# Two routing passes of a transformer layer: ScalarE splits the attention output at another place in its round, and the first pass gathers from the input and a table of four numbers per token

## The chip, the cores and the metric

One core of one Trainium2 chip runs the kernel. The metric is device time in microseconds of one execution; the median of the runs shown is what a change is compared by. Engines are named as the profile names them: PE is TensorE, PEld its weight load, DVE is VectorE, ACT is ScalarE, POOL is GpSimd, SP is SyncE. A name like SPq or POOLq is the queue of DMA-issuing and register instructions of that engine.

## The reference

The input x has 8 sequences of 1,024 tokens of 512 numbers (8,192 tokens). The layer is "macaron": half a feed-forward, attention, half a feed-forward.

```
x = x + 0.5 * ffn(layernorm(x), router_w, Wa, Wb)
x = x + attn(layernorm(x), w_q, w_k, w_v, w_o)
x = x + 0.5 * ffn(layernorm(x), router_w, Wa, Wb)

ffn:  logits = x / norm(x) @ router_w                   (8 experts)
      the two best experts of each token, weights = softmax over these two
      out = sum over the two of weight * (x @ Wa[e] @ Wb[e])   (512 -> 128 -> 512)
attn: 16 heads of 32, rope, causal softmax; w_q, w_k, w_v, w_o are made ternary
      by groups of 128 before use
```

## The kernel before, in words

The function `build` calls `feed_forward` (first pass, x to x1), `attention_phase` (x1 to `att`, without the product with w_o), and `feed_forward` again (second pass, x1 and `att` to the output). Each `feed_forward` has three phases, and in each phase every engine runs its own written-out list of instructions that meet at semaphores. No scheduler reorders anything: what stands first in an engine's list runs first, and an instruction that waits holds back all that stand behind it on that engine.

**Routing (`route_phase`).** The tokens are taken in 16 blocks of 512 (`nblocks`), each block as four tiles of 128 tokens (`TT`). For block n:

- SP loads the block of x (`load_x`, 1 MB, three buffers, L180), and stores it into a scratch tensor `x_rows` (L222). A row of `x_rows` is 516 numbers: the 512 of x and four more that the ranking phase fills in. In the first pass the stored block is the loaded one unchanged (SP waits for its load, then copies it out); in the second pass it is x plus the attention's output product.
- In the second pass only (`with_o`): SP loads a block `y` of the attention output (`load_y`, 1 MB, two buffers, L201). ACT makes its high part (`y_hi`, four casts, L330), POOL the rest (`split_y`, four subtractions, L270), PE multiplies both with w_o in 48 matmuls of 512 columns (`residual`, L471 to L473), and DVE adds each quarter to x (L378) and takes its statistics.
- ACT takes roots (`roots`, L298 and L299), DVE makes the scales of the block (`scales`, L399 to L411), ACT writes the normalised rows (`normalise`, four instructions, L308), PE turns them (`turn_x`, L482), ACT copies them back (`x_turned`, L317), PE multiplies with the router's weights (`logits`, L491) and sums the parts (`turn_logits`, L499).
- Beside that, the expert weights are loaded in eight pieces of 512 KB and split into high and low parts (`load_piece` L185, `weights_hi` L293 on ACT, `weights_lo` on POOL), in blocks 0 to 7.
- In the first pass only (`ternary`): one 256 KB piece of the attention weights for each block is loaded (`load_raw`, L190), reduced and thresholded on DVE (`signs`, from L423), combined on POOL, turned on PE, split and stored (`store_parts`, 512 KB, L195).

The order on PE is `residual(n+1)`, `logits(n-1)`, `turn_x(n)`, `turn_logits(n-1)`. The order on ACT in round n is

```
                normalise(n)
                if n >= 1:
                    logits_copy(n - 1)
                ...
                x_turned(n)
                if with_o and n + 2 < nblocks:
                    y_hi(n + 2)
                if n + 1 < nblocks:
                    roots(n + 1)
```

SP's list in round n is: store block n, `load_piece(n)`, `load_y(n+2)`, `load_x(n+3)` (which waits for the store of block n and for `normalise(n)`), `load_raw(n+1)`, `store_parts(n-2)`.

**Ranking (`rank_phase`).** Almost all on DVE: each token gets its place in a list that is sorted by pairs of experts. The four numbers of a token (mean, reciprocal deviation, the two weights) are made in the tile `aux` and stored by SP into the last four columns of `x_rows` (L629).

**Experts (`expert_phase`).** 91 tiles of 128 tokens that share a pair of experts. POOL issues an indirect DMA that gathers a tile's rows of 516 numbers (`gather`, L860, six buffers), and one that scatters a finished tile (`scatter`, L867). POOL's list is: six gathers, then for each tile t a scatter of tile t-6 and the gather of tile t. Both wait for DVE's last step on tile t-6 (`add_out`, L946). DVE normalises a gathered tile (L920) from the four numbers that stand in the row.

Of the kernel before, what the change touches and what calls it, by code (L numbers as in the profile page):

```python
# [15 lines left out]
P = 128  # L16
D = 512
# [50 lines left out]
def route_phase(nc, psum, tag, s, x_src, xs, w_router, w_a, w_b, raw_src=None, parts_dst=None, y_src=None,  # L68
# [9 lines left out]
    with ExitStack() as ctx:  # L78
# [90 lines left out]
        x_out = xs.rearrange("(n j p) d -> n p j d", p=P, j=TT)  # L169
# [5 lines left out]
        def _(sp):  # L175
            def load_x(n):
                if n >= XB:
                    sp.wait_ge(x_stored[n % XB], 16 * (n // XB))
                    sp.wait_ge(xn_ready, n - XB + 1)
                sp.dma_start(x[:, n % XB], x_in[n]).then_inc(x_loaded[n % XB], 16)  # L180
# [36 lines left out]
            for n in range(nblocks):  # L217
                if with_o:
                    sp.wait_ge(x_summed, TT * (n + 1))
                else:  # L220
                    sp.wait_ge(x_loaded[n % XB], 16 * (n // XB + 1))
                sp.dma_start(x_out[n][:, :, 0:D], x[:, n % XB]).then_inc(x_stored[n % XB], 16)  # L222
# [13 lines left out]
            for i in range(XB):  # L236
                sp.wait_ge(x_stored[i], 16 * len(range(i, nblocks, XB)))
# [52 lines left out]
        def _(act):  # L290
# [52 lines left out]
            for n in range(nblocks):  # L343
                normalise(n)
# [7 lines left out]
                if with_o and n + 2 < nblocks:  # L352
                    y_hi(n + 2)
# [109 lines left out]
        def _(pe):  # L463
# [49 lines left out]
            pe.wait_ge(wr_loaded, 16)  # L513
            if with_o:
                pe.wait_ge(wo_loaded, 16)
                residual(0)
            for n in range(nblocks):
# [15 lines left out]
def rank_phase(nc, psum, tag, s, xs):  # L533
# [7 lines left out]
    with ExitStack() as ctx:  # L541
# [85 lines left out]
        def _(sp):  # L627
            sp.wait_ge(aux_ready, 1)
            sp.dma_start(xs.rearrange("(j p) d -> p j d", p=P)[:, :, D:ROW], aux[:]).then_inc(aux_stored, 16)  # L629
# [175 lines left out]
def expert_phase(nc, psum, tag, s, xs, x_dst):  # L805
# [7 lines left out]
    with ExitStack() as ctx:  # L813
# [42 lines left out]
        def _(pool):  # L856
            def gather(t):
                if t >= XG:
                    pool.wait_ge(o_added, t - XG + 1)
                nc.gpsimd.indirect_dma_start(  # L860
                    out=xg[:, t % XG], out_offset=None, in_=xs,
                    in_offset=bass.IndirectOffsetOnAxis(ap=s.idx[:, t:t + 1].bitcast(U32), axis=0),
                    bounds_check=s.n * P - 1, oob_is_err=False).then_inc(xg_loaded[t % XG], 16)
# [50 lines left out]
        def _(dve):  # L914
            def normalise(t):
                dve.wait_ge(xg_loaded[t % XG], 16 * (t // XG + 1))
# [120 lines left out]
def feed_forward(nc, psum, tag, x_src, xs, x_dst, a, **more):  # L1037

    with ExitStack() as ctx:
# [6 lines left out]
        rank_phase(nc, psum, f"{tag}_rank", s, xs)  # L1046
        expert_phase(nc, psum, f"{tag}_expert", s, xs, x_dst)
# [695 lines left out]
def build(nc, a, out):  # L1743
# [9 lines left out]
    xs = scratch("x_rows", [tokens, ROW], F32)  # L1753
    att = scratch("att", [D, tokens], F32)
# [3 lines left out]
    with nc.psum_tensor("banks", [P, 8, D], F32) as psum:  # L1758
        feed_forward(nc, psum, "ffn1", x, xs, x1, a, raw_src=a["w_qkvo"], parts_dst=parts)
# [21 lines left out]
```

## Time and profile before

| | us |
|---|---|
| median of 3 runs | 3573.95 (3571.01 to 3576.66) |
| the profiled execution, its own time | 3578.91 |
| span of the profiled execution | 3576.9 |
| first pass: routing, ranking, experts | 0 to 194, to 250, to about 638 |
| attention | about 638 to 2754 |
| second pass: routing, ranking, experts | 2754 to 3134, to 3191, to the end |

| | PE | PEld | DVE | ACT | POOL |
|---|---|---|---|---|---|
| busy share of the span | 87% | 59% | 61% | 40% | 32% |

The busy share is an average over seven stages with different limits; the rows below are taken stage by stage. The profile's own page gives the DMA queue of SP 345 MB and that of POOL 67 MB.

### The profile page before, as it was taken

The page shows a single profiled execution, that of the slowest core. Times are in us where ns is not written, and L with a number is a line of the kernel's source. Part 1 is how long each engine was busy: PE and PEld are TensorE (multiplying, and loading weights), DVE is VectorE, ACT ScalarE, POOL GpSimd, SP SyncE. Part 2 cuts the span into 40 slices and gives each one's busy share as a digit, 9 for nine tenths or more (in the row PEclk, how much of TensorE's full clock was granted, in tenths as well). Part 3 has the DMA queues.
Part 4 walks back from the last instruction along what each step waited for, and adds up shares of the span by engine and source line. Part 5 has one row for each costly group of instructions (what it writes and reads, how often), then busy time and mean ns, then how long its engine had stood idle before and what let it go on. Part 6 is the DMA issues. An engine that isn't in the chain of part 4 may idle for free. (4 is left out here: it accounts for less than half of the span.)

```text
span 3576.9 us, 54303 instructions
## 1 busy us (share of the span) xinstructions
PE 3102.8 (87%) x18906; PEld 2097.5 (59%) x18906; DVE 2191.0 (61%) x5507; ACT 1435.5 (40%) x3160; POOL 1137.8 (32%) x1174
## 2 busy tenths in 40 slices
PE   4639999689999999999999999999986777749998
PEld 3428888455555555655555555555543655638887
DVE  6776666476656666567476576576452444376665
ACT  5523333134435344354354444445343333313333
POOL 4325554223223223222222223223222232125554
PEclk7769999889999999999999999999998878869999
DMA  8723331444443533534435335344342544223331
GB/s 280 267 33 100 106 103 60 159 131 123 117 125 95 150 93 90 159 87 121 127 91 142 106 95 137 106 113 118 89 101 83 177 155 141 92 29 103 104 108 42
DMA packets 195910, 416.75 MB, mean 117 GB/s; under 512 B 39718, under 2 KB 48934, under 8 KB 195648
## 3 DMA queue, kind: packets, MB, share of 16 engines
q1 hardware_dynamic: 164992, 345.31, 33.0%
q0 software_dynamic: 29120, 67.45, 6.0%
q8 instruction: 161, 2.64, 0.3%
q10 hardware_dynamic: 1536, 0.53, 0.1%
q14 instruction: 101, 0.83, 0.1%
HBM read 267.27 MB, written 173.80 MB: 123 GB/s over the span
## 5 line engine op out<-in xcount | busy, mean ns | idle before, releaser
L1390 ACT ACTIVATE att_probs<-banks 128x512 f32<-128x512 f32 (+3 forms) x1536 | 675.2, 500 | 717.3 <-PE banks L1645 713.2
L1497 DVE CUSTOM_DVE_ANT_0 banks<-banks,att_hide_k 128x128 f32<-128x128 f32 (+3 forms) x1024 | 491.7, 502 | 447.8 <-PE banks L1615 445.3
L1615 PE MATMUL banks<-att_ks,att_qs 96*128 96x512 f32 (+3 forms) x1536 | 569.0, 405 | 49.4 <-DVE att_mxp L1497 34.7
L1645 PE MATMUL banks<-att_qs,att_ks 97*128 97x512 f32 (+3 forms) x1536 | 535.1, 378 | 52.5 <-DMA att_qs<-att_mrow 24.6
L1320 POOL TENSOR_SCALAR_AFFINE_SELECT att_probs<-att_probs 128x512 f32<-128x512 f32 x256 | 162.4, 634 | 1142.5 <-ACT att_probs L1390 1142.5
L1615 PEld LDWEIGHTS banks<-att_ks,att_qs 96*128 96x128 f32 x1536 | 287.2, 192 | 405.6 <-DVE att_mxp L1497 204.3
L1500 DVE TENSOR_REDUCE att_mxp<-banks 128x1 f32<-128x512 f32 x512 | 349.9, 683 | 92.0 <-PE banks L1615 91.6
L1645 PEld LDWEIGHTS banks<-att_qs,att_ks 97*128 97x128 f32 x1536 | 289.9, 194 | 164.9 <-ACT att_probs L1390 78.0
L1666 PE MATMUL banks<-att_probs,att_v 128*32 128x512 f32 (+3 forms) x3072 | 347.4, 525 | 0.0
L1666 PE MATMUL banks<-att_probs,att_ones 128*32 128x512 f32 (+3 forms) x3072 | 331.6, 504 | 0.0
L933 DVE SCALAR_TENSOR_TENSOR ffn_expert_hs<-banks,ffn_xg,ffn_expert_hc 128x128 f32<-128x128 f32 x364 | 111.4, 347 | 230.4 <-ACT ffn_expert_hc L894 230.3
L1516 DVE RECIPROCAL att_den<-att_den 128x128 f32<-128x128 f32 x256 | 228.9, 926 | 35.8 <-ACT att_den L1397 35.8
L860 POOL DMA_INDIRECT ffn_xg<-x_rows,ffn_idx x182 | 187.4, 1030 | 153.2 <-SPq L813 94.9
L894 ACT ACTIVATE ffn_expert_hc<-banks,ffn_xg 128x128 f32<-128x128 f32 x364 | 113.7, 363 | 289.2 <-PE banks L999 289.2
L992 PE MATMUL banks<-ffn_wa,ffn_expert_xh 128*128 x1456 | 219.7, 294 | 1.5 <-ACT ffn_expert_xh L887 1.5
L1603 PE MATMUL banks<-att_xh,att_wqk 128*128 128x512 f32 x512 | 208.5, 407 | 2.5 <-DVE att_xl L1475 1.8
L471 PE MATMUL banks<-ffn_route_wo,ffn_route_yh 128*128 128x512 f32 x256 | 117.1, 457 | 107.2 <-POOL ffn_route_yl L270 85.3
L999 PE MATMUL banks<-ffn_wa,ffn_expert_xl 128*128 x1456 | 187.3, 272 | 19.1 <-issue 19.1
L1605 PE MATMUL banks<-att_xh,att_wqk 128*128 128x512 f32 x512 | 202.9, 396 | 0.0
L1604 PE MATMUL banks<-att_xl,att_wqk 128*128 128x512 f32 x512 | 202.8, 396 | 0.0
L1666 PEld LDWEIGHTS banks<-att_probs,att_ones 128*32 128x32 f32 x3072 | 102.6, 114 | 166.0 <-issue 155.0
L999 PEld LDWEIGHTS banks<-ffn_wa,ffn_expert_xl 128*128 128x128 f32 x1456 | 180.0, 193 | 23.0 <-issue 23.0
(217 smaller groups left out, 5611.1 us busy)
## 6 DMA issues: line engine op xcount, KB each, us to landing
att_qs<-rope_tmp SPq DMA_DIRECT2D x96, 512.0 KB, 6.9
att_ks<-rope_tmp SPq DMA_DIRECT2D x96, 512.0 KB, 13.4
ffn_route_x<-x SPq DMA_DIRECT2D x32, 1024.0 KB, 6.8
x_rows<-ffn_route_x SPq DMA_DIRECT2D x32, 1024.0 KB, 5.8
att_wqk<-weight_parts SPq DMA_DIRECT2D x32, 1024.0 KB, 5.8
rope_tmp<-att_roped_hi SPq DMA_DIRECT2D x64, 512.0 KB, 3.0
rope_tmp<-att_ra SPq DMA_DIRECT2D x64, 512.0 KB, 3.0
att_xt<-x SPq DMA_DIRECT2D x16, 1024.0 KB, 9.0
```

The costliest lines, as they stand in the source:

```text
L992: nc.tensor.matmul(bank[:, 2 * e * RANK:2 * (e + 1) * RANK], xh[:, t % 2, k], wa[:, bass.ds(off[e] + k * 2 * RANK, 2 * RANK)], start=e == ...
L999: mm = nc.tensor.matmul(bank[:, 2 * e * RANK:(2 * e + 1) * RANK], xl[:, t % 2, k], wa[:, bass.ds(off[e] + k * 2 * RANK, RANK)], start=Fals ...
L1390: nc.scalar.activation(probs[:, t % 2, h, first:QB], s_bank[n % RING][:, first:QB], ACT.Exp, scale=SCALE).then_inc(exp_done, 1)
L1497: nc.vector.tensor_tensor_reduce(out=bank, in0=bank, in1=hide_k[:, QB - (k1 - k0):], scale=1.0, scalar=-BIG, op0=ALU.add, op1=ALU.max, acc ...
L1500: nc.vector.tensor_reduce(out, bank, AX.X, ALU.max).then_inc(mx_read, 1)
L1516: ins = nc.vector.reciprocal(den[:, j, q], den[:, j, q])
L1603: nc.tensor.matmul(bank, wqk[:, r, 0, k], xh[:, k, t], start=k == 0, stop=False)
L1604: nc.tensor.matmul(bank, wqk[:, r, 0, k], xl[:, k, t], start=False, stop=False)
L1605: mm = nc.tensor.matmul(bank, wqk[:, r, 1, k], xh[:, k, t], start=False, stop=k == KT - 1)
L1615: nc.tensor.matmul(w_bank[c % RING][:, 0:k1 - k0], qs[0:3 * HD, u.g % 2, h, i * P:(i + 1) * P], ks[0:3 * HD, u.g % 2, h, k0:k1], start=Tru ...
L1645: nc.tensor.matmul(s_bank[n % RING][:, first:QB], ks[0:3 * HD + 1, u.g % 2, h, kt * P:(kt + 1) * P], qs[0:3 * HD + 1, u.g % 2, h, qb * QB ...
L1666: mm = nc.tensor.matmul(bank[rows, first:QB], w, probs[:, t % 2, h, first:QB], start=opening, stop=kt == (qb + 1) * QB // P - 1, skip_grou ...
```

## The change

In the second pass, ACT's `y_hi(n+2)` moves from behind `x_turned(n)` to the head of round n, ahead of `normalise(n)`; and PE waits for the router's weights behind `residual(0)` instead of ahead of it. In the first pass, x is no longer copied to `x_rows`: the experts gather 512 numbers of a token from the input itself and four from a table `x_aux` of 8,192 rows of four, which is two indirect DMAs for each tile where there was one. The second pass still builds and gathers rows of 516.

```diff
@@ SP, routing
             def load_x(n):
                 if n >= XB:
-                    sp.wait_ge(x_stored[n % XB], 16 * (n // XB))
+                    if with_o:
+                        sp.wait_ge(x_stored[n % XB], 16 * (n // XB))
                     sp.wait_ge(xn_ready, n - XB + 1)
...
                 if with_o:
                     sp.wait_ge(x_summed, TT * (n + 1))
-                else:
-                    sp.wait_ge(x_loaded[n % XB], 16 * (n // XB + 1))
-                sp.dma_start(x_out[n][:, :, 0:D], x[:, n % XB]).then_inc(x_stored[n % XB], 16)
+                    sp.dma_start(x_out[n][:, :, 0:D], x[:, n % XB]).then_inc(x_stored[n % XB], 16)
@@ ACT, routing
             for n in range(nblocks):
+                if with_o and n + 2 < nblocks:
+                    y_hi(n + 2)
                 normalise(n)
...
                 x_turned(n)
-                if with_o and n + 2 < nblocks:
-                    y_hi(n + 2)
                 if n + 1 < nblocks:
                     roots(n + 1)
@@ PE, routing
-            pe.wait_ge(wr_loaded, 16)
             if with_o:
                 pe.wait_ge(wo_loaded, 16)
                 residual(0)
+            pe.wait_ge(wr_loaded, 16)
@@ SP, ranking
-            sp.dma_start(xs.rearrange("(j p) d -> p j d", p=P)[:, :, D:ROW], aux[:]).then_inc(aux_stored, 16)
+            sp.dma_start(aux_dst.rearrange("(j p) d -> p j d", p=P), aux[:]).then_inc(aux_stored, 16)
@@ POOL, experts
-                nc.gpsimd.indirect_dma_start(
-                    out=xg[:, t % XG], out_offset=None, in_=xs,
-                    in_offset=bass.IndirectOffsetOnAxis(ap=s.idx[:, t:t + 1].bitcast(U32), axis=0),
-                    bounds_check=s.n * P - 1, oob_is_err=False).then_inc(xg_loaded[t % XG], 16)
+                for src, cols in row_parts:
+                    nc.gpsimd.indirect_dma_start(
+                        out=xg[:, t % XG, cols], out_offset=None, in_=src,
+                        in_offset=bass.IndirectOffsetOnAxis(ap=s.idx[:, t:t + 1].bitcast(U32), axis=0),
+                        bounds_check=s.n * P - 1, oob_is_err=False).then_inc(xg_loaded[t % XG], 16)
@@ DVE, experts
-                dve.wait_ge(xg_loaded[t % XG], 16 * (t // XG + 1))
+                dve.wait_ge(xg_loaded[t % XG], 16 * len(row_parts) * (t // XG + 1))
@@ build
+    aux = scratch("x_aux", [tokens, ROW - D], F32)
...
-        feed_forward(nc, psum, "ffn1", x, xs, x1, a, raw_src=a["w_qkvo"], parts_dst=parts)
+        feed_forward(nc, psum, "ffn1", x, None, aux, [(x, slice(0, D)), (aux, slice(D, ROW))], x1, a, raw_src=a["w_qkvo"], parts_dst=parts)
...
-        feed_forward(nc, psum, "ffn2", x1, xs, y, a, y_src=att, wo_src=parts[3 * NG:])
+        feed_forward(nc, psum, "ffn2", x1, xs, xs[:, D:ROW], [(xs, slice(0, ROW))], y, a, y_src=att, wo_src=parts[3 * NG:])
```

Two rounds of ACT's list in the second pass, before:

```order
L298 ACTIVATE ffn_route_root<-ffn_mv,ffn_route_eps_col 128x4
L299 ACTIVATE ffn_route_root<-ffn_mv,ffn_route_zero_col 128x4
L308 ACTIVATE ffn_route_xn<-ffn_route_x,ffn_route_shift,ffn_rstd 128x512 x4
L323 COPY ffn_route_lg<-banks 128x512
L293 CAST ffn_wa<-ffn_route_stage 128x8x128
L317 COPY ffn_route_xt<-banks 128x512 x4
L330 CAST ffn_route_yh<-ffn_route_yt 128x512 x4
```

and the same stretch with the change:

```order
L298 ACTIVATE ffn_route_root<-ffn_mv,ffn_route_eps_col 128x4
L299 ACTIVATE ffn_route_root<-ffn_mv,ffn_route_zero_col 128x4
L330 CAST ffn_route_yh<-ffn_route_yt 128x512 x4
L308 ACTIVATE ffn_route_xn<-ffn_route_x,ffn_route_shift,ffn_rstd 128x512 x4
L323 COPY ffn_route_lg<-banks 128x512
L293 CAST ffn_wa<-ffn_route_stage 128x8x128
L317 COPY ffn_route_xt<-banks 128x512 x4
```

The four casts of L330 now stand between the roots and the normalisation, for the same block n+2 as before.

The start of POOL's list in the first pass's experts, before (`ffn_xg` is the tile of gathered rows, `ffn_expert_res` a finished tile):

```order
L860 DMA ffn_xg<-x_rows,ffn_idx 128x516 x6
L867 DMA x<-ffn_expert_res,ffn_idx 8192x512
L860 DMA ffn_xg<-x_rows,ffn_idx 128x516
L867 DMA x<-ffn_expert_res,ffn_idx 8192x512
L860 DMA ffn_xg<-x_rows,ffn_idx 128x516
```

and the steady stretch of the same list with the change:

```order
L868 DMA x<-ffn_expert_res,ffn_idx 8192x512
L861 DMA ffn_xg<-x,ffn_idx 128x512
L861 DMA ffn_xg<-x_aux,ffn_idx 128x4
L868 DMA x<-ffn_expert_res,ffn_idx 8192x512
L861 DMA ffn_xg<-x,ffn_idx 128x512
L861 DMA ffn_xg<-x_aux,ffn_idx 128x4
```

POOL issues three indirect DMAs for each tile instead of two.

## Rows read from the trace of the kernel before

**Rows 1.** Three windows: columns are busy us of PE, PEld, DVE, ACT, POOL, clock, DMA share, GB/s
```profile
0.00:194.00 194.00, 110.23 (x576) 78.80 (x576) 135.33 (x496) 111.06 (x201) 80.98 (x70) 0.74 0.78 260
250.00:620.00 370.00, 354.68 (x2514) 323.62 (x2515) 240.51 (x538) 133.11 (x360) 183.01 (x179) 0.98 0.30 93
2754.00:3134.00 380.00, 276.13 (x1280) 216.91 (x1280) 161.63 (x352) 136.87 (x249) 99.00 (x82) 0.81 0.45 150
```
**Rows 2.** Waits, second pass's routing: us in total, times, longest us
```profile
PE banks L471 <- POOL ffn_route_yl L270: 85.3, 14, 6.4
```
**Rows 3.** Timeline, one round of the second pass's routing: start us, us, instruction, idle before
```profile
2989.74 0.80 PE L471 MATMUL banks<-ffn_route_wo,ffn_route_yh 128*128 128x512 f32 x1 [5.61 <-POOL ffn_route_yl L270]
...
3002.22 1.06 PE L491 MATMUL banks<-ffn_route_xt,ffn_route_wr 128*32 128x512 f32 x8
...
3003.45 0.51 SPq L201 DMA_DIRECT2D ffn_route_yt<-att  x1
...
3005.02 0.96 PE L499 MATMUL banks<-ffn_route_fold,ffn_route_lg 128*128 128x8 f32 x8
3005.87 2.20 ACT L330 CAST ffn_route_yh<-ffn_route_yt 128x512 fp32r<-128x512 f32 x4
3006.60 4.92 POOL L270 TENSOR_TENSOR ffn_route_yl<-ffn_route_yt,ffn_route_yh 128x512 fp32r<-128x512 f32 x4 [16.92 <-ACT ffn_route_yh L330]
...
3011.58 0.80 PE L471 MATMUL banks<-ffn_route_wo,ffn_route_yh 128*128 128x512 f32 x1 [5.60 <-POOL ffn_route_yl L270]
...
3011.98 2.93 ACT L308 ACTIVATE ffn_route_xn<-ffn_route_x,ffn_route_shift,ffn_rstd 128x512 f32<-128x512 f32 x4 [3.52 <-DVE ffn_route_shift L406]
```
**Rows 4.** Two windows of PE's matmuls with w_o, columns as in rows 1
```profile
2993.20:3001.90 8.70, 8.70 (x41) 7.18 (x39) 3.28 (x5) 0.00 (x0) 0.00 (x0) 1.00 0.37 122
...
3012.00:3016.00 4.00, 4.00 (x10) 3.09 (x10) 0.37 (x3) 2.91 (x4) 0.00 (x0) 0.50 0.00 0
```
**Rows 5.** Line L201, the 16 loads of y in the second pass: issue to landing
```profile
DMA to landing us min/median/max: 5.7/8.4/13.8
```
**Rows 6.** Timeline: the second pass's opening, and PE's last start of L471 after a wait
```profile
2760.78 4.92 POOL L270 TENSOR_TENSOR ffn_route_yl<-ffn_route_yt,ffn_route_yh 128x512 fp32r<-128x512 f32 x4 [4.51 <-ACT ffn_route_yh L330]
...
2768.23 0.77 PE L471 MATMUL banks<-ffn_route_wo,ffn_route_yh 128*128 128x512 f32 x1 [21.91 <-DMA ffn_route_wr<-router_w]
...
3102.73 0.80 PE L471 MATMUL banks<-ffn_route_wo,ffn_route_yh 128*128 128x512 f32 x1 [5.61 <-POOL ffn_route_yl L270]
```
**Rows 7.** Waits, first pass's routing, of DVE, ACT and SP's queue
```profile
DVE ffn_route_sums L423 <- DMA ffn_route_raw<-w_qkvo: 18.3, 10, 4.0
...
ACT ffn_wb L293 <- DMA ffn_route_stage<-w_b: 12.9, 4, 4.1
...
SPq L180 <- DMA x_rows<-ffn_route_x: 35.2, 12, 5.6
```
**Rows 8.** Timeline, DVE in the first pass's routing: the start of rounds 0, 14 and 15
```profile
11.41 0.18 DVE L399 RECIPROCAL ffn_route_inv<-ffn_route_root 128x4 f32<-128x4 f32 x1 [1.90 <-ACT ffn_route_root L299]
...
171.09 0.17 DVE L399 RECIPROCAL ffn_route_inv<-ffn_route_root 128x4 f32<-128x4 f32 x1
...
179.72 0.17 DVE L399 RECIPROCAL ffn_route_inv<-ffn_route_root 128x4 f32<-128x4 f32 x1
```
**Rows 9.** Timeline, POOL in the first pass's experts, one tile and the next scatter
```profile
402.20 1.02 POOL L867 DMA_INDIRECT x<-ffn_expert_res,ffn_idx  x1 [1.52 <-DVE ffn_expert_res L946]
...
403.52 1.03 POOL L860 DMA_INDIRECT ffn_xg<-x_rows,ffn_idx  x1 [0.30 <-issue]
...
406.07 1.02 POOL L867 DMA_INDIRECT x<-ffn_expert_res,ffn_idx  x1 [1.53 <-DVE ffn_expert_res L946]
```
**Rows 10.** Lines L920 and L860, 300 to 590 us: duration ns min/median/max; landing of L860
```profile
L920 DVE TENSOR_SCALAR ffn_expert_xn<-ffn_xg x72: 534/539/543, 303.3 to 588.2; 128x512 f32<-128x512 f32 x72
...
L860 POOL DMA_INDIRECT ffn_xg<-x_rows,ffn_idx x73: 1026/1026/1108, 299.4 to 588.1; - x73
...
DMA to landing us min/median/max: 2.1/3.4/4.3
```

More of the change, by code:

```diff
@@ L168, in route_phase @@
         x_in = x_src.rearrange("(n j p) d -> n p j d", p=P, j=TT)
-        x_out = xs.rearrange("(n j p) d -> n p j d", p=P, j=TT)
+        x_out = xs.rearrange("(n j p) d -> n p j d", p=P, j=TT) if with_o else None
         y_in = y_src.rearrange("(c p) (n t) -> n p c t", p=P, t=TB) if with_o else None
@@ L235, in _ @@
                 store_parts(nblocks - 1)
-            for i in range(XB):
-                sp.wait_ge(x_stored[i], 16 * len(range(i, nblocks, XB)))
+            if with_o:
+                for i in range(XB):
+                    sp.wait_ge(x_stored[i], 16 * len(range(i, nblocks, XB)))
             if ternary:
@@ L530, in _, with rank_phase @@
             turn_logits(nblocks - 1)
-def rank_phase(nc, psum, tag, s, xs):
+def rank_phase(nc, psum, tag, s, aux_dst):
     n, tiles = s.n, s.tiles
@@ L802, in _, with expert_phase @@
             mm.then_inc(ids_found, 1)
-def expert_phase(nc, psum, tag, s, xs, x_dst):
+def expert_phase(nc, psum, tag, s, row_parts, x_dst):
     tiles = s.tiles
@@ L1034, in _, with feed_forward @@
             output(tiles - 1, last)
-def feed_forward(nc, psum, tag, x_src, xs, x_dst, a, **more):
+def feed_forward(nc, psum, tag, x_src, xs, aux_dst, row_parts, x_dst, a, **more):
     with ExitStack() as ctx:
@@ L1045, in feed_forward @@
         s.keep_gathered(keep)
-        rank_phase(nc, psum, f"{tag}_rank", s, xs)
-        expert_phase(nc, psum, f"{tag}_expert", s, xs, x_dst)
+        rank_phase(nc, psum, f"{tag}_rank", s, aux_dst)
+        expert_phase(nc, psum, f"{tag}_expert", s, row_parts, x_dst)
         nc.clear_and_free_semaphores(s.sems)
```

## The prediction
> **What bounds the kernel now.** I read the windows by stage first, since the change touches three stages only [rows 1]. The first routing moves 260 GB/s with the DMA engines 0.78 busy, while no engine is busy more than 70% of it (DVE 135 of 194 us). The first pass's experts have PE busy 355 of 370 us at a clock of 0.98: PE sets the pace. In the second routing nothing looks full: PE 276 of 380 us, granted clock 0.81 on average.
>
> Then the waits of that routing. PE stood 85.3 us, in 14 rounds, for POOL's low parts of y [rows 2]. The timeline of one round shows the chain [rows 3]: PE starts the matmuls with w_o at 2989.74, ends them about 3002.2, spends 3.8 us on the router (to 5.98), and stands until 3011.58. Meanwhile ACT splits y (L330, from 3005.87) only after its copies of the turned rows, POOL follows for 4.92 us, and PE starts when POOL ends. A round took 21.84 us here, and (3102.73 - 2768.23) / 15 = 22.3 us on average [rows 6]. The gap costs twice: the matmuls behind it run at the low one of the two clock levels (10 started in 4.0 us at 0.50) until the clock comes back (41 in 8.70 us at 1.00) [rows 4]. That is 1.2 against 2.4 GHz.
>
> **Part 1, y split at the head of ACT's round.** Nothing is added: the same four casts, the same DMAs. The high parts of block n+2 need y loaded and PE finished with block n; the latter is old by then. So the load decides. SP issues it 1.2 us after PE's last w_o matmul of block n (3003.45 against 3002.2), and it lands in 5.7 to 13.8, median 8.4 us [rows 3, 5]. Counted from that end of `residual(n)` (0): y there at 1.2 + 8.4 = 9.6, casts 2.20 to 11.8, normalisation 2.93 to 14.7 [rows 3]. PE meanwhile does its router part of the block before (3.8), then `residual(n+1)` to 14.8 and `logits` to about 15.9, and only then wants the normalised rows. 14.7 is earlier than 15.9: the wait that the move puts ahead of the normalisation is hidden, with 1.2 us to spare. Behind it ACT holds the logits copy, a weight piece and the copies; PE's `turn_x` waits for it, and SP's next load of x, which three buffers cover. POOL's 4.92 us start at about 10.3 and end at 15.2, while PE wants them for `residual(n+2)` at 14.8 + 3.8 = 18.6: also hidden.
>
> So PE runs without a gap: 48 matmuls at 0.22 us (between 8.70/41 and a little more, since a window counts cut instructions) are 10.6 to 10.9 us, plus 3.8, plus a step of 0.1: 14.5 to 14.8 us a round. I take 15.1, for rounds in which y is late (the first eight carry a piece of weights ahead of y). If y is late by d in every round, only half of d shows, because block n+2 starts later too: two rounds = 20.2 + (time from residual's end to landing). With the median, 9.6, this is 14.9; with the longest, 15.0, it is 17.6.
>
> The opening: PE's first matmul waited for the router's weights at 2768.23, while POOL had finished at 2760.78 + 4.92 = 2765.7 [rows 6]. The moved wait gives between 0 (w_o's own load, not shown, may be as late) and 2.5; I take 2. Then the cost: in round 0 `normalise(0)` now waits for y(2), with no round in hand. Blocks 0 and 1 take about 13 + 11 us, but `turn_x(0)` comes at about 15 + 1 + 8.4 + 2.2 + 2.9 = 29.5, and `residual(2)` about 33 us after the start, with a cold clock (+2). Sum: 2766 + 33 + 2 + 13 x 15.1 = 2997 for the start of the last `residual`, against 3102.7: 105.4. Its own matmuls no longer start cold: 1 us more gained. **Second routing: -106 us**, from -112 (14.8 a round) to -72 (17.6).
>
> **Part 2, no copy in the first routing.** 16 stores of 1 MB go, a third of the stage's bytes, and with them SP's 35.2 us of waiting for a store before it loads x again [rows 7]. Behind that wait stand the loads of the attention weights (DVE waited 18.3 us for them) and of the pieces (ACT 12.9 us for the four of w_b alone). Fifteen rounds took 179.72 - 11.41 = 168.3 us, 11.2 each; the one round in which nothing was late took 179.72 - 171.09 = 8.63 [rows 8]. That is DVE's own length and the floor: at most 168.3 - 15 x 8.63 = 38.9 us. I don't take it: in the first eight rounds ACT has a weight piece as well and POOL blocks DVE's small steps, so I put 9.8 us there and 9.1 after, 8 x 9.8 + 7 x 9.1 = 142. **-26 us**, from -10 (only half the 18.3) to -38. SP's 16 issues of 0.4 us hide nothing.
>
> **Part 3, two gathers for a tile.** POOL's pitch is scatter to gather 403.52 - 402.20 = 1.32 us, and a tile takes PE 406.07 - 402.20 = 3.87 [rows 9]. No row shows a gather of 16 bytes for each of 128 rows. Bounds: 0.3, the gap that issuing alone costs; and 1.32 for a gather like the others; I take the upper one, since the number of rows is the same. Three then need 1.32 + 1.33 + 1.30 = 3.95 us, 0.08 more than a tile: POOL falls behind by 0.08 x 85 = 7 us over the stage. The six buffers give slack: a gather issued at 407.4 lands by 410.8 (3.4 us) [rows 10], and DVE reads that tile two tiles later, about 415: 4.4 us, less 1.3 for the second gather. Shown: 7 - 3 = 4 us at the end, and 1.3 at the start, where the first tile waits for both. **+5 us**, from +1 to +12. DVE's wait counts to 32 and has nothing behind it that isn't late with it. The table's store is as many 16-byte pieces as before, beside a ranking that lasts 56 us [rows 1]: 0. Attention, the second ranking and the second experts are unchanged: 0.
>
> **Sum.** -106 - 26 + 5 = -127. On the profiled execution 3578.9 - 127 = 3452; this execution is 5 us above the median of 3573.95, so the forecast is **3447 us**.
>
> **Rivals.**
> *A, y's load sets the pace.* With 3 MB for each 15 us instead of 22.3, landings come nearer the 13.8 end [rows 5]. The round is 17.6: 13 x 2.5 = 33 us lost, 3480. For it: at 260 GB/s loads were late in the first routing. Against: 3.1 MB / 15.1 us is 210, and y shares the queue with one store.
> *B, POOL sets the pace of the first experts.* If DVE's normalisation (0.54 us) keeps POOL out for its length, a tile takes 3.95 + 0.54 = 4.49: 91 x 0.62 = 56 us, less 3 of slack and the 5 counted, 3495. The durations speak against it [rows 10]: 73 gathers took 1026 ns at the median while the normalisation, which starts 0.1 us after them, kept 534 to 543. The Trainium skill (SBUF — State Buffer, Who interferes with whom) says that a VectorE instruction in a two-port mode and a GpSimd one exclude each other for the whole instruction, descriptor writing included; by that rule this rival would be the case, and the trace does not show such blocking here.
> *C, the copy was hidden anyway.* DMA leaves but ACT's and PE's chains keep the round at 11.2: -26 falls away, 3473. The 8.63 us round speaks against it [rows 8].
> *D, slower than before.* One mechanism: POOL's time for the second gather. To eat 127 us over 91 tiles it must add 1.4 us a tile beyond the 0.08, thus hold POOL 1.3 + 1.4 = 2.7 us or more, twice what the row of its neighbour shows [rows 9]. At 3.0 us it would be 91 x 1.78 = 162, about 3604. Only an unknown dearness of 16-byte rows speaks for it.
> *E, the move does nothing,* because the casts at the head still wait for something late (PE's release of the buffer): 3553. The round of rows speaks against it: that block ended a round earlier [rows 3].
>
> **How the numbers follow.** Forecast 0.68; A 0.12; B 0.09; C 0.06; D 0.02; E 0.03. The ends of the three terms give 3447 - 19 = 3428 at best and, with A or B, 3495 at worst; I keep 3424 to 3494, which leaves out D, E and half of B. A measurement of this kernel tells 0.2% (7 us) from no change. Faster by more: 0.97. Within: 0.01. Slower: 0.02.
>
> **What would show it.** In the changed profile: in the second routing no wait of PE's L471 for L270 of more than a few us in all, clock near 1.00 in that window and the window about 275 us long instead of 380; ACT's L330 waiting for the DMA of y instead; first routing about 168 us, DVE's wait for the attention weights near 0, DMA share nearer 0.6; three POOL issues for a tile at 1.3 us, tile pitch 3.87 to 3.95. It is wrong if ACT's wait shows up again at `turn_x` (A), if the pitch of tiles is 4.1 or more (B, D), or if DVE's rounds stay at 11.2 (C).

## The result, and the profile after

The changed kernel took 3488.99 us in the median of four runs (3475.26 to 3497.29), the kernel before 3575.30 in runs on the same chip (3571.01 to 3577.96). The ratio is 0.9753, with a 95% interval of 0.9733 to 0.9772: 86 us less, where 127 were forecast. The profiled execution took 3497.29 us with a span of 3495.3, against 3578.91 and 3576.9: 81.6 less in both.

The same three windows as in [rows 1], laid on the stages of the changed kernel (columns: length; busy us of PE, PEld, DVE, ACT, POOL; clock, DMA share, GB/s):

```profile
0.00:178.00 178.00, 105.12 (x576) 76.13 (x576) 146.59 (x496) 111.87 (x201) 81.41 (x72) 0.76 0.58 189
234.00:604.00 370.00, 351.88 (x2511) 321.17 (x2512) 241.88 (x536) 132.41 (x359) 276.69 (x269) 0.99 0.30 93
2740.00:3052.00 312.00, 261.17 (x1280) 208.81 (x1280) 112.53 (x352) 137.31 (x249) 100.21 (x82) 0.89 0.55 182
```

Three things stand there. The first routing is 16 us shorter at a DMA share of 0.58, yet DVE is busy *longer* with the same 496 instructions (146.6 us in 178 us, 135.3 in 194 before). The first experts look as before, but POOL is now busy 277 of 370 us. The second routing shrank to 312 us, not to the forecast 275, and the clock came back only to 0.89.

To see where the time went I cut each trace at fixed instructions: the first and last reciprocal of a routing (L399; one per round, so 15 rounds lie between them), the first gather, the first POOL instruction of attention (L1293 before, L1294 after), and the first load of y. In us:

| | before | after | difference | forecast |
|---|---|---|---|---|
| first routing, reciprocal to reciprocal | 168.3 | 151.8 | -16.5 | -26 |
| first experts, first gather to attention | 388.4 | 389.3 | +0.9 | +5 |
| attention | 2115.5 | 2117.4 | +1.9 | 0 |
| second opening, load of y to first reciprocal | 30.9 | 27.7 | -3.1 | -2 |
| second routing, reciprocal to reciprocal | 335.7 | 270.3 | -65.4 | -104 |

The forecast put the last two rows at -106 together. The rest (both rankings, the second experts) adds under 1 us. Between these two traces 45 us of the forecast are missing: 39 of them in the last row, 9.5 in the first, and the experts give 4 back. A round takes 18 to 21 us with a weight piece and 15.2 to 19.3 behind them, most often 17.1 or 17.2, where 15.1 was forecast; 22.3 was the mean before.

The waits of the second routing answer to [rows 2] (columns: us in total, times, longest us):

```profile
POOL ffn_route_yl L270 <- ACT ffn_route_yh L330: 170.3, 16, 13.5
ACT ffn_route_yh L330 <- DMA ffn_route_yt<-att: 149.1, 16, 12.5
...
PE banks L482 <- ACT ffn_route_xn L308: 37.8, 12, 5.3
...
PE banks L471 <- POOL ffn_route_yl L270: 19.5, 1, 19.5
```

PE's wait for POOL is gone but for the opening: the 85.3 us of [rows 2] were removed as intended. In its place PE waits at `turn_x` (L482) for the normalised rows, and ACT waits 149 us for y. SP's queue shows the other end of it (the same columns):

```profile
SPq L180 <- ACT ffn_route_xn L308: 194.7, 13, 16.7
SPq L221 <- DVE ffn_route_x L378: 46.7, 4, 19.4
```

The timeline of one round answers to [rows 3] (start us, us, instruction, idle before it):

```profile
2966.61 0.36 SPq L181 DMA_DIRECT2D ffn_route_x<-x  x1
2967.02 0.51 SPq L221 DMA_DIRECT2D x_rows<-ffn_route_x  x1
...
2967.57 0.51 SPq L202 DMA_DIRECT2D ffn_route_yt<-att  x1
...
2978.76 2.18 ACT L330 CAST ffn_route_yh<-ffn_route_yt 128x512 fp32r<-128x512 f32 x4 [8.99 <-DMA ffn_route_yt<-att]
...
2980.85 2.92 ACT L308 ACTIVATE ffn_route_xn<-ffn_route_x,ffn_route_shift,ffn_rstd 128x512 f32<-128x512 f32 x4
...
2983.82 1.97 PE L482 MATMUL banks<-ffn_route_ident,ffn_route_xn 128*128 128x128 f32 x16 [2.46 <-ACT ffn_route_xn L308]
2983.84 0.36 SPq L181 DMA_DIRECT2D ffn_route_x<-x  x1
...
2984.80 0.51 SPq L202 DMA_DIRECT2D ffn_route_yt<-att  x1
```

Read it as a ring. SP issues y at 2967.57; the cast starts 11.2 us later; the casts take 2.1 us, and the normalisation behind them ends at 2983.77. Only then does SP issue its load of x, because `load_x(n+3)` waits for `normalise(n)`. The store and the next load of y stand behind that load in SP's list, and the latter leaves at 2984.80: 17.23 us after the one before. 11.2 + 2.1 + 2.9 + 1.0 = 17.2: no other engine's work is in it. Before, the same chain spanned two rounds and had slack: y(n+2) held only `normalise(n+1)`, and what stands behind that is y(n+4). The move made it y(n+3). That is a reading of one round of one trace; the runs below test it.

### The profile page after: what moved, and what is told of

It is laid out like the page before. It is cut to its first block and busy times, and to the rows that moved or that the text cites. A ratio compares the mean times of both kernels' runs of the same rounds, so it can differ in the third digit from the quotient of the medians.

```text
span 3495.3 us, 54455 instructions
## 1 busy us (share of the span) xinstructions
PE 3083.8 (88%) x18906; PEld 2090.4 (60%) x18906; DVE 2156.1 (62%) x5507; ACT 1437.7 (41%) x3160; POOL 1233.2 (35%) x1265
## 5 line engine op out<-in xcount | busy, mean ns | idle before, releaser
L993 PEld LDWEIGHTS banks<-ffn_wa,ffn_expert_xh 128*128 128x128 f32 x1456 | 185.8, 191 | 2.3 <-issue 2.3
L1314 POOL TENSOR_TENSOR att_ra<-att_ra,att_roped_hi 128x512 fp32r<-128x512 f32 x128 | 163.8, 1301 | 9.2 <-ACT att_roped_hi L1371 9.2
```

The lines of the kernel that those rows point to most:

```text
L993: nc.tensor.matmul(bank[:, 2 * e * RANK:2 * (e + 1) * RANK], xh[:, t % 2, k], wa[:, bass.ds(off[e] + k * 2 * RANK, 2 * RANK)], start=e == ...
```

## The experiments

All times are medians. Each run is compared with the kernel before on its own chip (3577.6 to 3580.3 us on the four chips; before minus this is given). Attention, in which no run changes anything, took from 2095.5 to 2122.6 us in the thirteen traces besides that of before: totals of one trace don't show small effects, so I read small effects from the length of their own stage.

**The parts alone.** `y_back` is the changed kernel with `y_hi(n+2)` back behind `x_turned(n)`:

```diff
-                if with_o and n + 2 < nblocks:
-                    y_hi(n + 2)
                 normalise(n)
...
                 x_turned(n)
+                if with_o and n + 2 < nblocks:
+                    y_hi(n + 2)
```

> The changed kernel with y_hi(n+2) back behind x_turned(n); no copy in the first routing, two gathers and PE's later wait for the router's weights stay. It gives the first pass alone. From the traces (first routing 16.5 us shorter, the experts 0.9 us longer): 3557 to 3562 us, so a second routing of 335 us as before. Rival (the first pass and the later wait are worth what was forecast, -26, +5 and -2): 3552 us.

3557.81 us, ratio 0.9941 (0.9921 to 0.9961): 21 us less than before. First routing 152.1, second 338.2.

`y_alone` is the kernel before with the same block of two lines moved to the head of the round, and nothing else.

> The kernel before with y_hi(n+2) at the head of ACT's round and nothing else. Theory (the parts are in different stages and add up): 3575 - 65 = 3508 to 3512 us, second routing about 270 us long with rounds of 17.2 us and SP waiting for xn. Rival (PE's later wait matters more than 2 us at the opening): 3514 us or more.

3517.15 us, ratio 0.9822 (0.9806 to 0.9838): 62 us less. The second routing is 270.1 us, as expected; the total missed the expected 3508 to 3512 by 5 us, with attention 7 us longer in this trace. It lies where the rival put it, but the rival's cause isn't there: the opening is 30.5 us here against 27.7 in the changed kernel, and 28.0 in `y_back` against 30.9 before, so PE's later wait is worth 2.8 us wherever y is split. 62 + 21 = 83 of the 86: the parts add up.

**The ring through SP's list.** `x_late`, on the changed kernel:

```diff
@@ SP, at the end of round n, behind load_y(n + 2)
-                if n + XB < nblocks:
-                    load_x(n + XB)
+                late = 1 if with_o else 0
+                if n >= late and n + XB - late < nblocks:
+                    load_x(n + XB - late)
```

> The changed kernel, but in the second pass SP issues the load of block n+3 of x one round later: behind the store, the weight piece and load_y of round n+1, where normalise(n) is long done. Theory (a loop through SP's list: y landing, y_hi, normalise, load of x, store, load of y, 17.2 us a round): the loop is cut, the steady rounds fall to about 15.1 to 15.7 us, the second routing from 270 us to 240 to 250 us between its first and last reciprocal, the whole to about 3460 us (3450 to 3472), and SP no longer waits 16.7 us for xn. Rival (bandwidth: the 3 MB a round that land together take what they take, whoever issues them): a landing of y of 11 us again, rounds of 17 us, 3485 to 3492 us. Rival (ACT's list itself is the bound): the same 17 us, with ACT busy or waiting for xt and t, not for DMA.

3450.57 us, ratio 0.9646 (0.9630 to 0.9662): 129 us less than before, with a second routing of 224.1 us, 16 less than the low end of what was expected. The one moved line takes away the whole excess. The timeline of a round, and two windows (as above):

```profile
2937.67 0.36 SPq L221 DMA_DIRECT2D x_rows<-ffn_route_x  x1
...
2938.08 0.51 SPq L202 DMA_DIRECT2D ffn_route_yt<-att  x1
...
2938.68 1.04 SPq L181 DMA_DIRECT2D ffn_route_x<-x  x1
...
2945.43 2.18 ACT L331 CAST ffn_route_yh<-ffn_route_yt 128x512 fp32r<-128x512 f32 x4 [4.42 <-DMA ffn_route_yt<-att]
```

```profile
2760.00:2870.00 110.00, 103.48 (x549) 82.75 (x549) 50.81 (x166) 62.05 (x113) 51.80 (x35) 0.98 0.72 237
2870.00:2990.00 120.00, 116.43 (x639) 91.87 (x639) 56.51 (x178) 66.43 (x122) 37.75 (x29) 0.99 0.55 194
```

The next store leaves at 2952.37: 14.70 us, with PE busy 116 of 120 us and a clock of 0.99. SP's wait for `xn` fell from 194.7 us to 1.4 in all. But y also lands faster, 7.35 us from issue to cast against 11.2, so two things changed: the wait went, and y stands ahead of x. `x_mid` takes back the second and keeps nearly all of the first:

```diff
@@ SP, on x_late, behind load_piece(n)
+                late = 1 if with_o else 0
+                if n >= late and n + XB - late < nblocks:
+                    load_x(n + XB - late)
                 if with_o and n + 2 < nblocks:
                     load_y(n + 2)
-                late = 1 if with_o else 0
-                if n >= late and n + XB - late < nblocks:
-                    load_x(n + XB - late)
```

> As x_late (the load of x one round later, so that it waits for nothing), but issued between the store and load_y, so that a block of y again lands behind a store and a load of x that were issued just ahead of it. Theory (the wait of SP's list for normalise was the cost, the order of the transfers hardly matters): rounds of 14.7 to 15.3 us and 3450 to 3458 us. Rival (what x_late gained came from y no longer landing behind x: 7.4 us from issue to cast there, 11.2 in the changed kernel): y lands 10 to 11 us after its issue, ACT's round waits for it, rounds of 16 to 17 us and 3470 to 3485 us.

3463.38 us, ratio 0.9690 (0.9674 to 0.9706), second routing 242.9 us. Neither expectation holds alone: of the 46.2 us between 270.3 and 224.1, the load of x one round later gives 27.4, and y ahead of x the other 18.8. In one round of this trace

```profile
2942.04 0.36 SPq L181 DMA_DIRECT2D ffn_route_x<-x  x1
2942.45 1.30 SPq L202 DMA_DIRECT2D ffn_route_yt<-att  x1
...
2951.53 2.18 ACT L331 CAST ffn_route_yh<-ffn_route_yt 128x512 fp32r<-128x512 f32 x4 [6.33 <-DMA ffn_route_yt<-att]
```

y takes 9.1 us, and 8.4 to 10.8 in the rounds without a weight piece: behind 1 MB of x it is late often enough to cost 1.25 us a round. `x_mid` doesn't cut the list's wait wholly (columns as for the waits above):

```profile
SPq L180 <- ACT ffn_route_xn L309: 12.4, 7, 3.0
```

That rest doesn't explain the 18.8 us. The y that left on time, 0.95 us behind its store (2880.24), is the one for which PE then stood 1.86 us at `turn_x`, in a round of 16.6 us; the next, which SP's wait held to 2.85 us behind its store (2896.83), cost PE no wait, in a round of 14.7. The earlier rounds alternate in the same way.

`x_four` asks whether it was a matter of buffers: four of x, all loaded at the start, with SP's list written by the old rule.

```diff
-    XB, STAGES, RAWS = 3, 4, 3
+    XB, STAGES, RAWS = (4 if with_o else 3), 4, 3
```

> The changed kernel with four buffers of x in the second pass, and SP's list written by the same rule: load_x(n+4) at the end of round n, waiting for the store of block n and for normalise(n). Theory (the loop is in the wait of SP's list for normalise(n) ahead of the next store and load_y, not in a lack of buffers): the list still stops at normalise(n), rounds of 17 us, second routing 268 to 275 us between its first and last reciprocal, 3484 to 3495 us. Rival (three buffers are too few, x comes late): 3450 to 3470 us, like x_late.

3484.17 us, ratio 0.9745 (0.9714 to 0.9776), second routing 266.3 (2 us under the expected), steady rounds 16.7 to 17.7, and SP's queue still waits for `normalise`:

```profile
SPq L180 <- ACT ffn_route_xn L310: 179.8, 12, 16.9
```

The stage is 4 us shorter, no more than two traces of the changed kernel differ by (`changed_again`, below): a buffer more does not help, since the list stops at the same `normalise(n)`.

**Loading y earlier.** `y_first`, on the changed kernel:

```diff
@@ SP, head of round n
+                if with_o and n + 2 < nblocks:
+                    load_y(n + 2)
                 if with_o:
                     sp.wait_ge(x_summed, TT * (n + 1))
...
-                if with_o and n + 2 < nblocks:
-                    load_y(n + 2)
```

> The changed kernel, but in SP's round load_y(n+2) stands ahead of the store of block n (and the weight piece) instead of behind them; load_x(n+3) stays where it is. Theory (loop through SP's list): load_y is still issued only behind load_x(n+2), which waits for normalise(n-1); it leaves 0.5 to 1 us earlier and lands in about 9 us instead of 11, so a round shrinks by 1 to 3 us, to 14.5 to 16 us: 3445 to 3475 us. If the wait of SP on x_summed ahead of the store is what holds y, the gain is the larger one. Rival (bandwidth sets the period): no change, 3485 to 3492 us.

3476.27 us, ratio 0.9713 (0.9697 to 0.9730), second routing 252.9 us. It lies 1 us above the expected range and seemed to fit: a shorter ring, 16.36 us a round. It did not: `best_y` has the ring cut as well (it is `lo_dve`, below, with this same move).

> lo_dve (the load of x one round later, the low parts of the weight pieces on DVE in the first pass), and load_y ahead of the store as in y_first. Theory (with the loop cut the matrix engine sets the pace at 14.7 us a round, so an earlier y is hidden): the same as lo_dve within 2 us, second routing 222 to 225 us, 3436 to 3446 us. Rival (in the rounds with weight pieces, 14.8 to 15.5 us in x_late, y is still late): 3 to 5 us less.

3470.28 us, ratio 0.9710 (0.9684 to 0.9736), 30 us more than `lo_dve`, which it was expected to equal. The rounds take 16.3 us, though SP waits for `xn` nowhere. DVE's timeline in one round, POOL's one entry in it, and what PE then waits for:

```profile
2924.59 0.18 DVE L400 RECIPROCAL ffn_route_inv<-ffn_route_root 128x4 f32<-128x4 f32 x1 [1.73 <-ACT ffn_route_root L300]
2924.80 0.16 DVE L401 TENSOR_TENSOR ffn_route_newton<-ffn_route_inv 128x4 f32<-128x4 f32 x1
2925.00 0.16 DVE L402 SCALAR_TENSOR_TENSOR ffn_route_newton<-ffn_mv,ffn_route_newton 128x4 f32<-128x4 f32 x1
...
2925.14 5.04 POOL L271 TENSOR_TENSOR ffn_route_yl<-ffn_route_yt,ffn_route_yh 128x512 fp32r<-128x512 f32 x4 [11.30 <-ACT ffn_route_yh L331]
...
2925.19 1.27 DVE L403 TENSOR_SCALAR ffn_route_newton<-ffn_route_newton 128x4 f32<-128x4 f32 x1
2926.50 1.20 DVE L404 TENSOR_TENSOR ffn_rstd<-ffn_route_inv,ffn_route_newton 128x4 f32<-128x4 f32 x1
2927.74 1.22 DVE L407 SCALAR_TENSOR_TENSOR ffn_route_shift<-ffn_mv,ffn_rstd 128x4 f32<-128x4 f32 x1
...
2930.34 1.27 DVE L379 TENSOR_TENSOR ffn_route_x<-banks,ffn_route_x 128x512 f32<-128x512 f32 x2
...
2931.07 0.50 PE L476 MATMUL banks<-ffn_route_wo,ffn_route_yh 128*128 128x512 f32 x1 [1.35 <-DVE ffn_route_x L379]
```

Four subtractions of 1.26 us on POOL, and from the moment they begin each of these steps of DVE lasts about as long as one of them: 1.27, 1.20, 1.22 us, where it is 0.16 or 0.17 without POOL. The scales are done 3.1 us late. DVE's next sum begins 5.8 us after the round's first reciprocal (2.5 in `lo_dve`), and PE, whose next bank it must free, stands 1.35 us for it. With y loaded early, ACT casts it right behind the roots, and POOL begins just when DVE does its scales. The Trainium skill has this as a rule (SBUF — State Buffer, Who interferes with whom): a VectorE instruction with two inputs in SBUF, or in a two-port mode, and a GpSimd instruction that reads SBUF exclude each other, and the later one waits for the whole of the other. The trace agrees for L404 and L407, which have two inputs in SBUF: 1.20 and 1.22 us. L403 has one, and by the rule it would have to be in a two-port mode, which no run here shows. DVE's sums (L378, whose one input is in `banks`) kept 0.69 us and its statistics 0.68 in the second routing of all traces.

`y_first` has the same blocked steps (1.13, 1.08 and 1.08 us on average), so an early y met them with the ring and without it. Nor did the changes bring them in: in the 16 rounds of the second routing of the kernel before, POOL's subtractions met the scales as well (the third number from the end is the sum in us, the next the mean in ns),

```profile
L403 DVE TENSOR_TENSOR ffn_rstd<-ffn_route_inv,ffn_route_newton 128x4 f32<-128x4 f32 x16 | 19.6, 1226 | 0.5
L402 DVE TENSOR_SCALAR ffn_route_newton<-ffn_route_newton 128x4 f32<-128x4 f32 x16 | 17.0, 1065 | 0.6
L401 DVE SCALAR_TENSOR_TENSOR ffn_route_newton<-ffn_mv,ffn_route_newton 128x4 f32<-128x4 f32 x16 | 16.9, 1056 | 0.5
```

where PE stood waiting for POOL itself. In the changed kernel they are all back at 0.16 or 0.17 us, which accounts for the fall of DVE's busy time in that stage from 161.6 to 112.5 us. The trace of before could have warned of them.

`split_away` has the early y and moves only the moment of the subtractions:

```diff
@@ ACT, on best_y
-                if with_o and n + 2 < nblocks:
-                    y_hi(n + 2)
                 normalise(n)
+                if with_o and n + 2 < nblocks:
+                    y_hi(n + 2)
```

> best_y with y_hi(n+2) behind normalise(n) instead of ahead of it, so that y is still loaded first, but POOL's subtractions for y (5.0 us, released by the first cast) begin when DVE's scales of the round are done. Theory (what made best_y's rounds 16.35 us was POOL's subtractions beside DVE's scales, whose four steps of 0.16 us took 1.15 to 1.27 us each, so that DVE's next sum and with it PE's two residual banks came late): the scales take 1.6 us again, rounds of 14.7 us, 3434 to 3446 us. Rival (an early load of y itself delays the round, by the order of the transfers): 16.3 us a round again and 3463 to 3476 us. Second rival (ACT, now with the casts ahead of the logits' copy and of x_turned, holds PE): rounds of 15.5 to 17 us with PE waiting for ACT's xt.

3422.83 us, ratio 0.9566 (0.9542 to 0.9590): 158 us less than before, the best of all, and 11 us below the expected range's low end. The same stretch of a round, and a window:

```profile
2906.62 0.17 DVE L403 TENSOR_SCALAR ffn_route_newton<-ffn_route_newton 128x4 f32<-128x4 f32 x1
2906.83 0.16 DVE L404 TENSOR_TENSOR ffn_rstd<-ffn_route_inv,ffn_route_newton 128x4 f32<-128x4 f32 x1
...
2910.06 2.17 ACT L331 CAST ffn_route_yh<-ffn_route_yt 128x512 fp32r<-128x512 f32 x4
2910.74 5.04 POOL L271 TENSOR_TENSOR ffn_route_yl<-ffn_route_yt,ffn_route_yh 128x512 fp32r<-128x512 f32 x4 [9.66 <-ACT ffn_route_yh L331]
```

```profile
2780.00:2880.00 100.00, 100.00 (x549) 79.41 (x548) 48.16 (x153) 59.21 (x109) 49.03 (x34) 1.00 0.72 244
```

PE is busy 100 of 100 us at a clock of 1.00: 14.7 us a round, with weight pieces too. The second routing is 216.2 us, 7.5 less than `lo_dve`; 5.8 of these are its first round (11.0 against 16.8), in which `normalise(0)` no longer waits for y(2). The attention of this trace was another 7.1 us shorter than that of `lo_dve`, which is none of the edit's doing. So of the difference to `lo_dve` in the totals I claim only the 7.5 us of the stage. Whether the casts behind `normalise(n)` alone, with SP's list as in the changed kernel, would have cut the ring as well, no run tried.

**The first routing.** There DVE's small steps showed the same. In its first eight rounds (10 to 95 us) of the changed kernel, a step each of 0.16 us elsewhere (the same columns):

```profile
L400 DVE TENSOR_TENSOR ffn_route_newton<-ffn_route_inv 128x4 f32<-128x4 f32 x8 | 10.1, 1264 | 0.3
L401 DVE SCALAR_TENSOR_TENSOR ffn_route_newton<-ffn_mv,ffn_route_newton 128x4 f32<-128x4 f32 x8 | 7.6, 949 | 0.3
```

In the kernel before the same rows read 368 and 428 ns, in `y_alone`, which keeps the copy of x, 306 and 428, in `y_back`, which leaves it out, 1255 and 946: it is the rounds without the copy that meet POOL more. `lo_wait` (on `x_late`) moves POOL's low part of a weight piece to a moment when DVE's scales are done, and out of its old place:

```diff
@@ POOL, first pass, ahead of quantise(n)
+                if ternary and 1 <= n <= len(pieces):
+                    pool.wait_ge(scales_ready, n + 1)
+                    weights_lo(n - 1)
```

> x_late, and in the first pass POOL makes the low part of weight piece n one round later, when DVE's scales of that round are done, so that POOL's 2.35 us subtraction stands beside no small tensor-tensor step of DVE. Theory (in rounds 1 to 8 of the first routing DVE's 128x4 product, 0.16 us elsewhere, waits 2.3 us beside POOL's subtraction, on the path of the round): those rounds fall from 10.9 to about 9.3 us, the first routing from 152 to about 140 us, the whole to about 3440 us. Rival (the rounds are bounded by ACT's and DVE's other steps): no change, 3448 to 3454 us. Second rival (the subtraction then blocks DVE's threshold steps instead): no change or slower.

3447.99 us, ratio 0.9634 (0.9611 to 0.9656); first routing 150.7 us (152.0 in `x_late`), the eight rounds 10.8 as before. The second rival won, in this form:

```profile
86.44 2.36 POOL L276 TENSOR_TENSOR ffn_wb<-ffn_route_stage,ffn_wb 128x1024 fp32r<-128x1024 f32 x1 [0.89 <-DVE ffn_route_shift L410]
86.47 2.36 DVE L413 TENSOR_SCALAR ffn_route_norm<-ffn_route_norm 128x4 f32<-128x4 f32 x1
```

The block only moved to the next small step. `lo_dve` (on `x_late`) takes the subtraction from POOL and gives it to DVE:

```diff
@@ DVE, round n, behind parts_lo(n - 1)
+                if ternary and n < len(pieces):
+                    dve.wait_ge(w_hi, n + 1)
+                    nc.vector.tensor_tensor(pieces[n][2], staged(n), pieces[n][1].bitcast(F32),
+                                            ALU.subtract).then_inc(w_lo, 1)
```

> x_late, and in the first pass the low parts of the eight weight pieces are made by DVE, behind its statistics of the round, and not by POOL. Theory (the blocked product costs 2.1 us a round, the subtraction costs DVE about 1.2 us): the eight rounds fall by about 1 us each, 3440 to 3446 us, and the product takes 0.16 to 0.5 us in all of them. Rival (no blocking, DVE just has more to do): the eight rounds grow by 1.2 us each, about 3460 us.

3439.80 us, ratio 0.9625 (0.9605 to 0.9644); first routing 143.9 us, 8.1 less. The subtraction costs DVE 1.69 to 1.85 us (1.2 expected), partly in the time in which DVE waited for the roots. The rounds with weights went from 10.6 to 10.0 and the later ones from 9.6 to 9.1, since POOL's last subtraction fell into the first of them. So taking POOL's subtractions away gives 8.1 us, net of what they cost DVE; the first routing missed its forecast by 9.5.

**The second gather.** `tables` (on `x_late`) gathers twice in the second pass too, and its `x_rows` has rows of 512:

```diff
-        feed_forward(nc, psum, "ffn2", x1, xs, xs[:, D:ROW], [(xs, slice(0, ROW))], y, a, ...)
+        feed_forward(nc, psum, "ffn2", x1, xs, aux, [(xs, slice(0, D)), (aux, slice(D, ROW))], y, a, ...)
```

> x_late, and the second pass too keeps the four numbers in the table and gathers twice; its scratch tensor of rows has 512 numbers a row instead of 516. It measures the second gather in a stage where DVE sets the pace. Theory (a second gather costs POOL about 1.3 us a tile, and POOL has that much to spare where a tile takes 3.87 us): the experts of the second pass grow by 0 to 5 us, the store of the four numbers stays at 13 to 15 us, 3450 to 3456 us. Rival (a gather of 16 bytes a row is dear for the queue: tile pitch over 4.2 us): 3480 us or more.

3454.90 us, ratio 0.9654 (0.9632 to 0.9676). The second experts took 391.8 us from the first gather to the end, against 387.0 in `x_late`: +4.8 (386.4 to 388.6 in all traces with one gather there). In the first pass all twelve traces with two gathers lie between 389.3 and 391.7, the two with one gather took 388.4 and 386.6: about +3. The pitch, in the changed kernel's trace:

```profile
401.16 0.99 POOL L861 DMA_INDIRECT ffn_xg<-x_aux,ffn_idx  x1 [0.31 <-issue]
402.45 1.03 POOL L868 DMA_INDIRECT x<-ffn_expert_res,ffn_idx  x1 [0.30 <-issue]
403.78 1.04 POOL L861 DMA_INDIRECT ffn_xg<-x,ffn_idx  x1 [0.30 <-issue]
405.13 0.99 POOL L861 DMA_INDIRECT ffn_xg<-x_aux,ffn_idx  x1 [0.31 <-issue]
406.42 1.03 POOL L868 DMA_INDIRECT x<-ffn_expert_res,ffn_idx  x1 [0.30 <-issue]
```

406.42 - 402.45 = 3.97 us, and POOL waits for nothing in this stretch. From 300 to 590 us the pitch is 3.98 us in the median and 4.04 in the mean (3.87 and 4.01 before): some tiles take longer, 4.9 us before, and there POOL catches up. The store of the table took 22 us to land in both passes of this run, not 13 to 15; ranking hides it.

**Repeat.** `changed_again` is the changed kernel, unedited.

> The changed kernel as it is, on the same chip as the two above, so that they can be compared with it: 3484 to 3495 us, second routing 270 us, first routing 152 us, both within 1.5 us of the first trace; the attention's length, in which no instruction is changed, may differ by 10 us or more between traces of one kernel.

3489.74 us, ratio 0.9759 (0.9732 to 0.9787). First routing 151.6. The second routing is 274.1, 4 us from the first trace and more than the 1.5 expected; with the ring cut the stage repeats more exactly (`x_late`, `lo_wait`, `lo_dve` and `tables` lie between 223.7 and 224.3).

## Why the prediction was right in direction and 40 us too large

- **The measured 3489 us lies inside the stated 3424 to 3494, and that is partly luck.** The upper end stood there for rivals A and B, at 3480 and 3495, and a ring that neither of them describes filled the same place. (The ends of the three terms below the forecast, -6, -12 and -4, add to -22 and not to -19.)
- **The mechanism of part 1 held.** The wait of L471 for L270 is gone, ACT waits for the DMA of y instead, and where nothing else interferes PE runs without a gap at 14.7 us a round (forecast 14.5 to 14.8).
- **Its failed step** is the half sentence "and SP's next load of x, which three buffers cover". I had listed SP as waiting behind the moved casts and dismissed it by the number of buffers. What counted was not when x arrives but what stands behind its load in SP's list: the store and the load of y, on which the same casts wait. `x_late` gives 46 us back by one moved line, `x_four` 4 by a buffer, within the scatter of the stage. By "two rounds = 20.2 + landing" an 11.2 us landing would have cost 1.2 us a round (20.2 + 1.2 + 11.2 = 32.6, 16.3 a round); with the ring, one round is the landing and 6 us. The 20.2 itself has no working: casts 2.20, normalisation 2.93, the router's rest 2.7 and `residual` 10.8 are 18.6, which would make it 15.5 a round.
- **The landing was too short as well**: 8.4 us from issue was taken, and 10.5 to 12.1 us came from issue to cast in the rounds without a weight piece, with ACT waiting for the DMA.
- **Rival A was near in size and right in a part of the cause.** It gave 17.6 us a round by crowded transfers, and its sign came, a wait at `turn_x` (37.8 us); 18.0 was the mean. Of the 46 us, 27 went with the list alone; the other 19 are y landing behind x (`x_mid` against `x_late`), which is A's kind of cause. The term, forecast at -106 with the opening, measured -68.5; with the ring cut and y first it is -114.3 (second routing -111.7, opening -2.6).
- **The opening**: the moved wait was put at 2 us and gave 2.8. The cost of `normalise(0)` waiting for y(2) was named; `split_away` shows it as 5.8 us.
- **Part 2, -26, measured -16.5.** The store's waits went as said (SP no longer waits for a store; DVE waits 2.9 us for the attention weights instead of 18.3). "POOL blocks DVE's small steps" stood in the text, but in the term of 9.8 us a round it was too small; those eight rounds took 10.6. Without the copy POOL's subtraction met the scales more fully, 1264 and 949 ns a step instead of 368 and 428. `lo_dve` gives 8.1 us back, net.
- **Part 3, +5, measured +0.9** in this pair of traces and about +3 over all of them. The 16-byte gather costs POOL 0.99 us, as taken; that tiles take 3.87 us was read from one of them, and the 73 gathers of [rows 10] in 288.7 us give 4.01 on average, above the 3.95 that POOL needs. Rival D's dear gather was not there.
- **Rival B's block is there, smaller than feared.** The prediction's evidence against it, normalisations of 534 to 543 ns, came from rounds in which they started about 0.1 us after a gather. In the changed kernel they start at other moments:

```profile
L921 DVE TENSOR_SCALAR ffn_expert_xn<-ffn_xg x72: 534/541/784, 301.7 to 588.5; 128x512 f32<-128x512 f32 x72
```

```profile
523.35 1.03 POOL L868 DMA_INDIRECT x<-ffn_expert_res,ffn_idx  x1 [0.30 <-issue]
...
523.86 0.76 DVE L921 TENSOR_SCALAR ffn_expert_xn<-ffn_xg 128x512 f32<-128x512 f32 x1
```

Fifteen of the 72 lasted 642 to 784 ns, and all of these began 0.48 to 0.63 us after the start of a POOL indirect DMA; in return POOL's 2 KB gather, 1.04 us at the median, lasted up to 1.29. So the two do hold each other up, by 0.25 us at most and not by the rival's 0.54 a tile; that it is the same rule of the Trainium skill again is likely and not shown. In the routings, where the prediction had not applied that rule, it cost more.
- **Attention's 0** holds as an expectation: it moved by 1.9 us here, within its scatter.
- Rival C (hidden copy) and E (the move does nothing) fell: -16.5 us, and no wait for a late release of a buffer.

## What to carry to other kernels

When a wait is moved ahead of an instruction, follow the semaphore that this instruction raises into every in-order list, the DMA-issuing one above all, and ask what stands behind that wait there; if the list then issues what the moved wait is for, the round has become a ring, and its length is the sum along it; here a fourth buffer did not shorten it. Issue first the load that is waited for first, and put a load whose buffer is freed late behind the others. An earlier start of POOL's work is not free either: look which small steps of DVE it will stand beside.

## What the runs showed of the hardware that was not expected

- A 128x4 step of DVE with both inputs in SBUF, and a 128x4 tensor-scalar step too, lasted as long as the POOL subtraction that it met: up to 2.36 us for 0.17 (`lo_wait`), 1.14 to 1.27 in `best_y`. It cost 1.65 us a round there (16.35 against 14.7). In the kernel before it happened in the second routing too, while PE waited for POOL itself.
- DVE's normalisation of 0.54 us lasted up to 0.78 when it began 0.48 to 0.63 us into one of POOL's indirect DMAs, and 0.54 when it began 0.1 us into one.
- A subtraction of 1.69 to 1.85 us on DVE itself was cheaper for the round than the same one of 2.36 us on POOL beside DVE's small steps, by 0.5 us.
- Without a weight piece in the round, 1 MB of y took 7.4 to 9.2 us from issue to cast ahead of x (`x_late`), 8.4 to 10.8 behind it (`x_mid`) and 10.5 to 12.1 behind it in the ring (the changed kernel), through one queue.
- An indirect DMA of 128 rows holds POOL 0.99 us for 16 bytes a row and 1.04 us for 2 KB a row, at the median.
- Attention, unchanged, varied by 27 us between traces; so a total of one trace says little of an edit worth 5 us, its stage does.
